# Walking the second expert stage half of the tokens by half, its first half routed during attention

### What does this kernel compute?

```python
x = x + tanh(g_xattn[0]) * xattn0(layernorm(x), ctx)
x = x + tanh(g_ffn[0])   * ffn0(layernorm(x))          # first expert stage: top 4 of 32
x = x + tanh(g_xattn[1]) * xattn1(layernorm(x), ctx)   # 32 query heads, 8 key heads, size 8
x = x + tanh(g_ffn[1])   * ffn1(layernorm(x))          # second expert stage

def ffn1(h):                    # h: 1024 tokens x 256
    s = sigmoid(h @ Wr.T + br)                     # 32 experts in 8 groups
    top 4 groups by the sum of their two best, then top 6 experts in them
    w = s[top6] / (sum + 1e-20) * 2.5
    acc = sum over 32 experts e of  gate[:, e] * (relu(h @ W1[e].T) ** 2) @ W2[e].T
    return acc + relu(h @ Ws1.T) ** 2 @ Ws2.T
```

### What does the change do?

- The stage walks 68 units: all 34 chunks for the first 512 tokens, then all 34 for the second 512. Each weight chunk is loaded and split twice. The loop is unrolled.
- Weights have three buffers (`WRING`), and the first three chunks are split near the end of attention.
- Rank weights come as rows of 512 in four buffers (`CRING`), issued three units ahead. The matmul that spread the first expert's weights goes, with its `select` table.
- Normalising, transposes and routing of the first half move to attention steps 45 to 63, in smaller pieces, through PSUM bank 7 (shared with the other transposes). Those of the second half stand between units 0 and 23.
- For every unit DVE computes `gated`, `act` and the low part; ACT makes the high part (`act_high`). The shared chunks are no longer ACT's and POOL's.
- The first half's output is added and stored during the second pass.

```diff
+NUNIT = 2 * NC1
+WRING, CRING = 3, 4
...
-        XBANK = [[0, 1, 4, 2], [0, 1, 6, 7]]
+        XBANK = [[0, 1, 4, 2], [7, 7, 6, 7]]
...
-        D_STATS, D_APPLY, D_FLIP, D_LOGITS, D_STATS2, D_APPLY2, D_ROUTE = 4, 6, 8, 9, 9, 11, 10
+        F_STATS, F_APPLY, F_FLIP = {45: 0, 46: 1}, {47: 0, 48: 1}, {51: 0, 52: 1}
+        F_LOGITS, F_BACK, F_EXP, F_CW = 55, 57, 58, 63
+        F_ROUTE = {57: (0,), 58: (1, 2, 3, 4), 59: (5, 6), 60: (7,), 61: (8, 9)}
+        G_STATS, G_APPLY = 49, 50
+        G_FLIP, G_LOGITS, G_BACK, G_EXP, G_CW, G_CWS = 2, 4, 6, 7, 22, 23
+        G_ROUTE = {6: 0, 8: 1, 9: 2, 10: 3, 11: 4, 12: 5, 13: 6, 14: 7, 15: 8, 16: 9}
...
# SyncE
+            for u in range(NUNIT):
+                if u + WRING < NUNIT:
+                    load(u + WRING)
+                if u == 0:
+                    sp.wait_ge(cw_written, 16)
+                    load_cw(SHARED)
...
+                if u + WRING < NUNIT and (u + WRING) % NC1 >= SHARED:
+                    load_cw(u + WRING)
...
# GpSimd
+            for u in range(WRING):
+                w_low(u)
             add_o(4 * NB - 1)
...
+            for u in range(WRING, NUNIT):
+                w_low(u)
...
# ScalarE
+            def w_high(u):
+
+                sc.wait_ge(w_in[1][u % WRING], 16 * (u // WRING + 1))
+                if u >= WRING:
+                    sc.wait_ge(down_done, u - WRING + 1)
+                sc.activation(w_hi[:, u % WRING, :], w_raw[:, u % WRING, :], ACT.Copy).then_inc(whi_done, 1)
...
+            def act_high(u):
+
+                sc.wait_ge(act_done, u + 1)
+                if u >= 2:
+                    sc.wait_ge(down_done, u - 1)
+                sc.activation(act_hi[:, u % 2], nonlin[:, u % 2], ACT.Copy).then_inc(acthi_done, 1)
...
+                if step in (59, 60, 61):
+                    w_high(step - 59)
             save_oq(4 * NB - 1)
...
             save_cw(0)
+            for u in range(NUNIT):
+                act_high(u)
...
+                if 1 <= u and u + WRING - 1 < NUNIT:
+                    w_high(u + WRING - 1)
...
# TensorE
+                    pe.wait_ge(whi_done, u + 1)
+                    if u >= 2:
+                        pe.wait_ge(act_done, u - 1)
                     m = 0
                     for wp, xp in ((w_hi, xT_hi), (w_hi, xT_lo), (w_lo, xT_hi)):
+                        if m == 4:
+                            pe.wait_ge(wlo_done, u + 1)
...
+                inner(0)
+                for u in range(1, NUNIT):
+                    if u == NC1:
+                        pe.wait_ge(xlo_ready, 2 * KC)
+                    inner(u)
+                    down(u - 1)
+                    if u == G_FLIP:
+                        pe.wait_ge(ot_read, 4 * NB)
+                        x_flip(2)
+                        x_flip(3)
+                    if u == G_LOGITS:
+                        logits(1)
+                    if u == G_BACK:
+                        logits_flip(1)
+                    if u == G_CW:
+                        flip_cw(1)
+                down(NUNIT - 1)
...
# VectorE
+            def unit_act(u):
+
+                h, c = u // NC1, u % NC1
+                gated, w = product[:, 0], cwB[:, u % CRING, :]
+                ve.wait_ge(gate_ready, u + 1)
...
+                if c < SHARED:
+                    ve.tensor_scalar(gated, bank[u % 2], 0.0, None, ALU.max).then_inc(gated_done, 1)
+                else:
+                    ve.wait_ge(cw_in[u % CRING], 16 * sum(v % NC1 >= SHARED for v in range(u % CRING, u + 1, CRING)))
+                    ve.scalar_tensor_tensor(gated, bank[u % 2], 0.0, w, ALU.max, ALU.mult).then_inc(gated_done, 1)
+                ve.wait_ge(gated_done, u + 1)
+                if u >= 2:
+                    ve.wait_ge(actlo_done, u - 1)
+                ve.scalar_tensor_tensor(nonlin[:, u % 2], bank[u % 2], 0.0, gated, ALU.max, ALU.mult).then_inc(act_done, 1)
+
+            def unit_low(u):
+
+                ve.wait_ge(acthi_done, u + 1)
+                if u >= 2:
+                    ve.wait_ge(down_done, u - 1)
+                ve.tensor_tensor(act_lo[:, u % 2], nonlin[:, u % 2], act_hi[:, u % 2].bitcast(F32),
+                                 ALU.subtract).then_inc(actlo_done, 1)
...
+                for u in range(NUNIT):
+                    if u:
+                        unit_low(u - 1)
+                    unit_act(u)
+                    if u == 0:
+                        ve.wait_ge(o_added, 4 * NB)
+                        ln_stats((6, 7))
+                    if u == 1:
+                        ln_apply(13, (6, 7))
+                    if u == G_FLIP:
+                        x_low(2)
+                        x_low(3)
+                    if u in G_ROUTE:
+                        route_sigmoid(1, G_ROUTE[u])
+                    if u in (NC1 + 1, NC1 + 2):
+                        add_y(u - NC1 - 1)
+                unit_low(NUNIT - 1)
```

More of the change, by code:

```diff
@@ L197, in build @@
         ctx_in, ctxtok_in, ident_in, rows_in = sem("ctx_in"), sem("ctxtok_in"), sem("ident_in"), sem("rows_in")
-        select_in = sem("select_in")
         x_in = [sem("x_in0"), sem("x_in1")]
-        w_in = [None, [sem("w1_in0"), sem("w1_in1")]]
+        w_in = [None, [sem("w1_in%d" % i) for i in range(WRING)]]
         mrow_in = sem("mrow_in")
@@ L221, in build @@
         cw_written = sem("cw_written")
-        cw_in = [sem("cw1_in0"), sem("cw1_in1")]
+        cw_in = [sem("cw1_in%d" % i) for i in range(CRING)]
         order_loaded, order_set = sem("order_loaded"), sem("order_set")
@@ L320, in _, with load, load_cw @@
                 load_y(n)
[L322 to L342, removed]
+            def load(u):
+                if u >= WRING:
+                    sp.wait_ge(wlo_done, u - WRING + 1)
+                sp.dma_start(w_raw[:, u % WRING, :], w1_d[u % NC1]).then_inc(w_in[1][u % WRING], 16)
+            def load_cw(u):
+                h, c = u // NC1, u % NC1
+                if u >= CRING:
+                    sp.wait_ge(gated_done, u - CRING + 1)
+                row = cw1_d[c - SHARED:c - SHARED + 1, h * HALF:(h + 1) * HALF]
+                sp.dma_start(cwB[:, u % CRING, :], row.broadcast_to([P, HALF])).then_inc(cw_in[u % CRING], 16)
+            for u in range(WRING):
+                load(u)
             for mq in range(4 * NB):
@@ L352, in _ @@
                     load_y(7)
[L353 to L359, removed]
-            ot = out_d.rearrange("b (s p) d -> p (b s) d", p=P)
-            for q in range(4):
+            ot = out_d.rearrange("b (s p) d -> p (b s) d", p=P)
+            for u in range(NUNIT):
[4 more added lines that the diff above has]
+                    load_cw(SHARED)
+                if u + WRING == NC1 + SHARED:
+                    sp.wait_ge(cw_written, 32)
+                if u + WRING < NUNIT and (u + WRING) % NC1 >= SHARED:
+                    load_cw(u + WRING)
+                if u in (NC1 + 4, NC1 + 5):
+                    q = u - NC1 - 4
+                    sp.wait_ge(x_done[2], q + 1)
+                    sp.dma_start(ot[:, 2 * q:2 * q + 2], x[:, 2 * q:2 * q + 2]).then_inc(out_done, 16)
+            for q in range(2, 4):
                 sp.wait_ge(x_done[2], q + 1)
@@ L493, in _ @@
                     add_o(step // 4 - 1)
-                if b == NB - 1 and k in (D_STATS, D_STATS + 1):
-                    ln_rstd(10 + k - D_STATS, (2 * (k - D_STATS), 2 * (k - D_STATS) + 1))
-                if b == NB - 1 and k == D_STATS2:
+                if step in F_STATS:
+                    ln_rstd(10 + F_STATS[step], (2 * F_STATS[step], 2 * F_STATS[step] + 1))
+                if step == G_STATS + 3:
                     ln_rstd(12, (4, 5))
[L499 to L505, removed]
+            for u in range(WRING):
+                w_low(u)
             add_o(4 * NB - 1)
-            w_low(0, 0)
             ln_rstd(13, (6, 7))
[L511 to L520, removed]
+            for u in range(WRING, NUNIT):
+                w_low(u)
         @block.scalar
@@ L584, in x_save, with x_high @@
                               ACT.Copy).then_inc(xhi_ready, 1)
[L586 to L592, removed]
+            def x_high(u):
+                h, k = u // KC, u % KC
+                sc.wait_ge(xT_ready, 4 + u + 1)
+                sc.activation(xT_hi[:, k, h * HALF:(h + 1) * HALF], bank[XBANK[1][u]],
+                              ACT.Copy).then_inc(xhi_ready, 1)
             def save_logits(h):
@@ L870, in x_flip_first, with x_flip @@
                              xT_ready if u == 3 else None)
[L872 to L881, removed]
+            def x_flip(u):
+                h, k = u // KC, u % KC
+                pe.wait_ge(xn_ready, NT + 4 * h + NT + 4)
+                for tt in range(4):
+                    flip(bank[XBANK[1][u]][:, tt * P:(tt + 1) * P], xn[:, 4 * h + tt, k * P:(k + 1) * P],
+                         xT_ready if tt == 3 else None)
             def logits_first(b):
@@ L1018, in blocks, with flip_cw, inner @@
```

(104 more changed lines are left out.)

211 lines of the change are left out of this document (56 added, 155 removed).

### What does the profiler show before the change?

How to read it: one execution, slowest core, us unless ns; L and a number is a source line. 1 busy time by engine, 2 the same in 40 slices (tenths; PEclk the granted TensorE clock), 3 DMA queues, 4 the chain that set the end, 5 groups by cost and what they waited for, 6 DMA issues and landing times.

```text
span 651.8 us, 11490 instructions
## 1 busy us (share of the span) xinstructions
PE 568.9 (87%) x3741; PEld 443.8 (68%) x3741; DVE 405.1 (62%) x948; ACT 223.2 (34%) x443; POOL 257.0 (39%) x292
## 2 busy tenths in 40 slices
PE   7957969999999999626887878777999999999996
PEld 3556858888888888523433333345798988998986
DVE  4695453333323232278486868656688888888887
ACT  2373323333333333313577777535111011111010
POOL 1122956666767666505336200114222222222221
PEclk8755659999999999855599999859899999999999
DMA  9954222233323333151020000000343444443441
GB/s 322 432 222 169 90 57 88 91 97 92 98 90 94 95 93 87 56 156 64 1 68 2 4 2 2 2 17 21 103 146 145 143 127 126 136 145 145 140 130 68
DMA packets 25893, 67.80 MB, mean 104 GB/s; under 512 B 4763, under 2 KB 12475, under 8 KB 25084
## 3 DMA queue, kind: packets, MB, share of 16 engines
q1 hardware_dynamic: 17996, 49.75, 21.8%
q0 software_dynamic: 6048, 16.52, 9.0%
q10 hardware_dynamic: 1808, 0.98, 0.6%
HBM read 56.63 MB, written 10.49 MB: 103 GB/s over the span
## 4 chain that ended last, share of the span: by engine, by line
PE 77%; DVE 10%; ACT 4%; issue 4%; DMA 2%; POOL 2%; DVEq 0%; ACTq 0%; SPq 0%; POOLq 0%
PE psum L1026 15%; PE psum L1054 14%; PE psum L790 10%; PE psum L972 9%; PE psum L965 7%; PE psum L1227 5%; PE psum L1195 4%; PE psum L991 4%; PE psum L993 4%; ACT ex L751 2%; DVE row_max L1662 2%; PE psum L936 1%; DVE x L1544 1%; POOL cell L418 1%; PE psum L838 1%
## 5 line engine op out<-in xcount | busy, mean ns | idle before, releaser
L381 POOL TENSOR_TENSOR w_lo<-w_raw,w_hi 128x512 fp32r<-128x512 f32 x34 | 53.1, 1562 | 135.9 <-ACT w_hi L578 135.9
L1662 DVE TENSOR_REDUCE row_max<-psum 128x4 f32<-128x1024 f32 x64 | 77.7, 1223 | 24.4 <-PE psum L1158 24.3
L410 POOL DMA_INDIRECT ys_scratch<-yb,to_row x63 | 62.3, 990 | 44.5 <-ACT yb L691 42.5
L751 ACT ACTIVATE ex<-psum 128x1024 f32<-128x1024 f32 x64 | 65.6, 1025 | 32.9 <-PE psum L1195 31.5
L578 ACT ACTIVATE w_hi<-w_raw 128x512 fp32r<-128x512 f32 x34 | 21.5, 632 | 154.6 <-PE psum L1054 154.6
L404 POOL DMA_INDIRECT xg<-xs_scratch,from_row x63 | 61.7, 980 | 22.0 <-issue 18.6
L1533 DVE COPY actT<-psum 128x256 f32<-128x256 f32 x63 | 26.8, 425 | 69.6 <-PE psum L790 69.6
L972 PE MATMUL psum<-w_c,xTb 128*128 x252 | 66.1, 385 | 0.0
L1614 DVE SCALAR_TENSOR_TENSOR product<-psum,cwB 128x512 f32<-128x512 f32 x64 | 44.3, 692 | 17.6 <-PE psum L1026 14.7
L965 PE MATMUL psum<-w_e,xTb 128*128 x252 | 52.9, 333 | 0.6 <-ACT xTb L676 0.6
L1227 PE MATMUL psum<-ex,v 128*32 128x256 f32 x512 | 47.1, 444 | 5.1 <-ACT oq L717 4.5
(11 more groups left out here) (214 smaller groups left out, 1151.9 us busy)
## 6 DMA issues: line engine op xcount, KB each, us to landing
cwB<-cw_scratch SPq DMA_DIRECT2D x31, 512.0 KB, 4.0
w_e<-in_we SPq DMA_DIRECT2D x4, 2560.0 KB, 21.1
w_raw<-in_w SPq DMA_DIRECT2D x34, 256.0 KB, 3.8
w_c<-in_wc SPq DMA_DIRECT2D x2, 3072.0 KB, 24.2
yk<-ys_scratch SPq DMA_DIRECT2D x8, 512.0 KB, 4.5
xs_scratch<-xn SPq DMA_DIRECT2D x1, 1024.0 KB, 13.3
out_x<-x SPq DMA_DIRECT2D x4, 256.0 KB, 2.4
xg<-xs_scratch,from_row POOLq DMA_INDIRECT x63, 3.4
```

What stands on the lines that cost most here:

```text
L381: pool.tensor_tensor(w_lo[:, slot, :], w_raw[:, slot, :], w_hi[:, slot, :].bitcast(F32), ALU.subtract).then_inc(wlo_done, 1)
L410: pool.indirect_dma_start(ys_d, bass.IndirectOffsetOnAxis(to_row[:, b:b + 1], 0), yb[:, b % YRING], None).then_inc(y_out[b % YRING], 16)
L751: sc.activation(ex[:, step % 3], psum[:, 4:6, :].rearrange("p g (j s) -> p (g j) s", j=2), ACT.Exp, scale=SCORE_SCALE).then_inc(exp_done, 1)
L1662: ve.tensor_reduce(row_max[:, 2 * b + st, 2 * jp:2 * jp + 2, 2 * gp:2 * gp + 2].rearrange("p j g -> p g j"), psum[:, 2 * (pr % 2):2 * (pr ...
```

### What were the times without the change?

| | |
|---|---|
| time, median of 3 | 651.0 us (648.01 to 653.58) |
| profiled execution | 653.66 us, span 651.8 us, mean granted PE clock 0.893 |
| PE / PEld busy | 568.9 us (87%) / 443.8 us (68%) |
| DVE / ACT / POOL busy | 405.1 us (62%) / 223.2 us (34%) / 257.0 us (39%) |
| DMA | 67.80 MB, mean 104 GB/s |
| chain that ended last | PE 77%, DVE 10%, ACT 4% |

### What was expected?

The matrix engine was taken to bound the second expert stage. 651 us less 11 for earlier start and stalls, plus 4 for ring and routing pieces, less 4 for clock gave 640 us, range 631 to 650.

### What happened to the run time?

Run time went down by 2.8%.

The changed kernel takes 633.0 us (median of 4 runs, 627.53 to 638.19) against 651.2 us before (median of 4, 648.01 to 653.58); the ratio is 0.9717, with a 95% interval of 0.9649 to 0.9785, so it is faster by 2.2 to 3.5%. The profiled execution took 633.43 us, its span is 631.6 us, at a mean granted clock of 0.908.

What follows compares the result with a forecast made beforehand.

Steps and rivals of the forecast that it cites:

- What bounds the stage: Second expert stage: the matrix engine sets the pace, busy all 20 us of a settled stretch, the vector engine 17.43.
- 2.83 us a block: Settled second expert stage: matrix engine's time per block, from 127 to 128 matmuls in 20 us, 18 to a block.
- stalls that go: Start of the second expert stage: 10 us of stalls vanish, less 3 us that flips and logits still cost between units.
- a clock that returns sooner: Matrix engine, at half clock at first in the second expert stage, returns sooner to full clock: 4 us saved.
- pieces of routing that show: Routing pieces on the vector engine mostly hide in its wait for the cast; 1 us of cost shows.
- The earlier start: Second expert stage begins sooner, the first half's routing being held in attention: 4 us saved.
- the wait of 2.52 us for the low weight part: Before the second expert stage: this wait goes, since three units are split before attention ends.
- the ring of vector engine, ScalarE and vector engine: Each unit's path through the cast on ScalarE: 2.85 to 2.9 us against 2.83, costing about 3 us over 68 units.
- The strongest way to the other side: The ring takes 3.1 us a unit with all waits, adds 18 us, ends at 655 us; slower overall had chance 0.10.
- Twice the weight traffic: Second expert stage: weights are loaded twice, which at a DMA share of 0.45 has room.

### Why was the prediction right in the main and wrong on the units?

The forecast was 640 us within 631 to 650; 633.0 us was measured. The main cause of the outcome is the opening of the second expert stage: from its first matmul to the end of the eighth unit the kernel takes 31.15 us instead of 39.95, because the matrix engine has units of the first half to run while the second half is normalised, transposed and routed. It was idle there for 5.33 us, in waits for the second half's low part and for rank weights, and now is for 1.62 us. With the old order of the units put back, and with it the routing of the second half in the opening, but all else of the change kept, it was idle for 15.6 us, the first eight units took 53.5 us and the kernel 655.3 us.

- **What bounds the stage.** The prediction said the matrix engine. That holds: it is busy all 20 us of a settled window in both kernels. The pace was read wrongly: 2.83 us a block, from 127 to 128 matmuls in a window of 20 us, which also counts those under way at the window's edges. By their ends, blocks of the kernel before took 2.82 and 2.93 us in turn, 2.87 on average.
- **The opening.** The prediction took 7 us net for stalls that go and 4 us for a clock that returns sooner, less 1 us for pieces of routing that show: 10 us. Measured are 8.8 us, but made up otherwise. The engine's idle time fell by 3.7 us, about half the stalls of the forecast. Its busy time fell by 5.1 us, from 34.63 to 29.53. Part of that is the clock: from the first matmul to the end of the eighth unit it was at 0.50 (1.2 of 2.4 GHz) from 435.29 to 440.5 us and again, after a wait of 2.37 us, from 457.5 to 461.0, and in the changed kernel only from 426.48 to 430.0, that is 5.2 us less, worth an estimated 2.6 us. Another part the sum lacked: the flips and spreading of the rank weights took 0.60, 1.09, 1.01 and 1.12 us in this stretch, some of it at the low clock, and now stand elsewhere or are gone. The window from 430 to 440 us, busy 6.65 of 10 us, from which the prediction read its waiting blocks, is half the end of attention, and nearly all of the idle time lies there: from 435 to 440 us the engine was busy 4.61 of 5.
- **The earlier start.** The prediction took 4 us. Attention steps 45 to 63 gave 1.76 us and the way from the last exponential to the first matmul 2.09 us, 3.85 us together. The reason given was wrong: the wait of 2.52 us for the low weight part was said to go because three chunks are split early. With the split alone put back behind attention, the first matmul still came 3.93 us after the last exponential, sooner than the 4.43 us of the changed kernel. The wait goes because the new code asks for the low part only ahead of its fifth matmul. The early split pays later: without it the engine waited 1.38 and 4.12 us for low parts in the first two units, the first eight took 35.9 us and the kernel 636.56 us, in one run. The prediction also had no term for routing the first half in time: with that routing put at later steps the kernel took 640.98 us in one run, and the first matmul came 8.8 us after the last exponential instead of 4.4, as the engine's program has the flip of the rank weights ahead of it.
- **The cast on ScalarE: the step that failed.** The prediction had "2.85 to 2.9 us" for the ring of vector engine, ScalarE and vector engine, a shade over the matrix engine, so that "68 units give back about 3 us". The ring goes round in 2.82 us, as its hand-overs take 0.09 us and not 0.12 or more, no longer than the matrix engine's own unit, and nothing is given back. Instead the 60 units after the eighth gained 2.16 us, since the 2.82 and 2.93 us that took turns before became 2.82 nearly throughout. What evens the pace is not shown: it was even with the old order of the units and with the cast on the vector engine, and uneven with the early routing alone, which leaves the unrolled loop with its waits, or the buffers. The longer of two blocks was the one in which a new weight chunk began.
- **What the move to ScalarE was worth.** The prediction weighed it as a cost. The weights are now split twice, so GpSimd subtracts in every unit, and the vector engine's low part is held up when it starts after that subtraction. With the cast put back on the vector engine the two met in most units: the low part took 1.66 us instead of 0.69, a unit 3.48 us and the kernel 676.56 us. With one wait more, which starts GpSimd after the low part, settled units were at 2.82 us again and the kernel at 641.61 us. So the move to ScalarE cost the settled units nothing, and against that last kernel it saved 8.6 us, in the units that also route. The Trainium skill, "SBUF — State Buffer", section "Who interferes with whom", says that a VectorE instruction with two SBUF inputs contends with a GpSimd instruction that reads SBUF; the trace agrees, by these 1.66 us for 0.69.
- **The strongest way to the other side**, a ring of 3.1 us, did not come: 2.82 us. A ring of 3.48 us does exist one edit away, and the prediction's sum of single durations had no term that could have shown it.
- **Twice the weight traffic.** It was said to have room, and has: the DMA share is 0.56 to 0.68 in the settled windows, and no unit waits there.

So a sum near the measured time is in part luck: the term for the ring had the wrong sign, the opening was right in size by other parts, and of the 20.2 us between the two profiled spans 4.96 lie ahead of attention step 45, in code that the change leaves as it was, where the kernel before ran at 0.50 of the clock for longer. How much of that is in the medians stays open. That the order of the units is needed in this kernel is shown. How the other 15.2 us divide between order, split and routing is not, since the parts need each other: the early routing alone, put into the kernel before, gave 649.93 us, ratio 0.9963 with an interval of 0.9917 to 1.001.

### What carries over to other kernels?

Where a stage needs something prepared per half of its tokens, let it run all its chunks over the half that is ready, and put the preparation of the other half in pieces between them: sixteen units that held most of these pieces took 45.9 us, 0.8 more than at 2.82 us each, and the opening became 8.8 us shorter. When a change doubles the work of an idle engine, ask which operations of the busy engine are held up beside it, and where in the unit the two start; a sum of durations does not show that. A part of a change that gives nothing alone, as the early routing here, may still be what the rest stands on.

### What was not expected of the hardware?

A meeting of two engines can hold itself: with the cast on the vector engine 53 of 68 low parts took over 1 us (median 1.66, shortest 0.68), though the vector engine's own work fills only 2.51 of a unit's 2.82 us (17.78 of 20 us from 520 to 540 us once the wait is in). The delay of 0.97 us on top of 2.51 makes up the 3.48 us of a unit, and probably it holds itself because it moves both engines by the same amount. One wait that shifted GpSimd's start from 0.21 us before the low part to 0.71 us after it brought 3.48 us a unit back to 2.82. The effect is not tied to the large operands: in the kernel before, a scaling of 4 numbers per partition on the vector engine took 1.28 us beside a subtraction of GpSimd, and 0.17 us without one:

```profile
429.78 0.17 DVE L1431 TENSOR_SCALAR wsum<-wsum 128x4 f32<-128x4 f32 x1
...
455.75 1.26 POOL L504 TENSOR_TENSOR act_lo<-nonlin,act_hi 128x512 fp32r<-128x512 f32 x1 [1.24 <-ACT act_hi L734]
455.76 1.28 DVE L1431 TENSOR_SCALAR wsum<-wsum 128x4 f32<-128x4 f32 x1
```
